# Runs of 2 KB in the stack transfers, a second residual buffer, and tensors laid out by partition, in a gated cross-attention block

## The chip, the cores and the metric

One core of a Trainium2 chip. The metric is the device time of one execution in microseconds: 2594.0 before the change, the median of 3 runs from 2593.01 to 2596.64.

## The reference

Batch 32, 256 tokens, width 512, 16 heads of 32, hidden width 1536, all in float32. Cut to what is computed:

```python
def rope(x): ...        # pairs (x0, x1) -> (x0*cos - x1*sin, x1*cos + x0*sin), by token and pair
q = rope(layernorm(x) @ Wq.T);  k = rope(ctx @ Wk.T);  v = ctx @ Wv.T      # 16 heads of 32
s = where(mask & causal, q @ k.T / sqrt(32), -inf)
x = x + tanh(g_xattn) * (softmax(s) @ v @ Wo.T + bo)
n = layernorm(x)
x = x + tanh(g_ffn) * ((silu(n @ wg.T) * (n @ wu.T)) @ wd.T)   # wg, wu, wd: integers / 127
```

## The kernel before, in words

There are two phases, each a block of instruction streams written by hand, one in order for each engine, tied together by semaphores. `attention_phase` makes x + gate*(attention) for all 32 batch rows and stores it to `x2_dram`; `ffn_phase` loads it back and makes the output. Only the attention phase is reordered by the change; the second phase is touched in the layout of its loads and stores (L894, L898).

To keep float32 precision, each matmul operand is split into a rounded part (`_hi`) and the rest (`_lo`), and a product is three matmuls: hi*hi, hi*lo, lo*hi. For the scores this is done with one matmul a head: a stack of 96 partitions holds, for q, hi, hi, lo of the 32 features of a head, and for k, hi, lo, hi. The stacks are filled by DMAs from `t_hi` and `t_lo`, SBUF to SBUF (`stack_half`, L245 to L258): for k and q each, two halves of 8 heads, each in six DMAs of 128 KB (three parts, even and odd features), 24 a row. Semaphores count a half (`stacked[name][half]`), and `score` waits for a half before its first head.

The attention loop is a software pipeline. Each engine runs `body(b)`, with 16 steps s, one a head, and in body(b) there are together: the scores and the softmax of row b, the q and v projections of row b+1, the output projection of row b-1 (steps 8 to 11), and the transposes of x and the k projection of row b+2 (steps 12 to 15). TensorE's order is in `body` of its stream; before each piece of a projection it waits for its operand: `project_along("o", b-1, ...)` for `out_split`, all four groups of it, `project_across("k", b+2, ...)` for `ctx_split`, `transpose_x` for `xn_ready`.

GpSimd (POOL) has, in `body(b)`, in this order: rope of k (b+1), first half; `split_out(b-1, 2)` (L343); rope of k, second half; `residual(b-1)` (L337: x plus gate*bo, written over x_res, waiting for the DMA of x_res); rope of q, first half; `split_out(b-1, 3)`; rope of q, second half; `inverse_std(b+2)` (L305); `normalise(b+2, t)` twice (L312, from x_raw into xn); `split_ctx(b+2)` (L299). A rope (L321 to L329) is two adds, a rounding copy into `t_hi`, and a subtraction into `t_lo`. The copy into `t_hi` waits until the stack transfers that read the old contents have landed.

SyncE (SP) issues every DMA of the phase, in this order in `body(b)`: second stack half of row b, k and then q (after the scores of row b-1 are all made); x and ctx of row b+2; the residual's x of row b-1, into the one x_res, after the store of x2 of row b-2 has landed; first stack half of row b+1, k and then q; the mask; the store of x2 of row b-1. A wait on SP holds all DMAs behind it.

VectorE does the rope products, masks and scores, statistics, and `add_residual(b-1, t)` at steps 10 and 12 (L590); ScalarE the exponentials, and rounding copies.

In the old layout the projected features stand in tiles 2u+odd (u: which 8 heads), with partition = pair*8 + head of the eight. So one stack DMA reads one tile's 128 partitions with 256 floats (1 KB) each and writes 16 partitions.

Of the kernel before, what the change touches and what calls it, by code (L numbers as in the profile page):

```python
# [15 lines left out]
P = 128  # L16
# [11 lines left out]
STACK_DMAS = 6  # L28
HALF_HEADS = H // 2
ROPE_BASE = 10000.0  # L30
BIG = 1.0e30
# [42 lines left out]
def attention_phase(nc, x, ctx_t, mask, g_xattn, wq_t, wk_t, wv_t, wo_t, bo, cos, sin, causal, ident, x2_dram):  # L74
# [4 lines left out]
    with ExitStack() as ctx:  # L79
# [33 lines left out]
        rope_sin = sb("rope_sin", [P, 2, 2, S])  # L113
        t_hi = {n: sb(f"{n}t_hi", [P, KT, S], F32R) for n in "qk"}
        t_lo = {n: sb(f"{n}t_lo", [P, KT, S], F32R) for n in "qk"}
        stack = {n: sb(f"{n}_stack", [STACK, H, S], F32R) for n in "qk"}
# [35 lines left out]
        ctx_split = sem("ctx_split")  # L152
        res_loaded = sem("res_loaded")
        res_ready = sem("res_ready")
# [32 lines left out]
        x2_ready = sem("x2_ready")  # L187
        x2_stored = sem("x2_stored")

# [14 lines left out]
        @block.sync  # L204
        def _(sp):
            for dst, src in ((identity, ident), (cos_sb, cos), (sin_sb, sin), (causal_sb, causal)):
                sp.dma_start(dst[:], src).then_inc(consts_loaded, 16)
            sp.dma_start(gate[:, :], g_xattn.to_broadcast([P, 1])).then_inc(consts_loaded, 16)
            sp.dma_start(gate_bo[:, :], bo.to_broadcast([P, D])).then_inc(consts_loaded, 16)

            def load_weight(n):
                if n >= 2:

                    sp.wait_ge(weight_split, n - 1)
                rows = list(weights.values())[n].rearrange("(k p) n -> p k n", p=P)
                sp.dma_start(w_stage[n % 2], rows).then_inc(weight_loaded[n], 16)

            def load_x(b):
                if b.exists:
                    tokens = x[b.row].rearrange("(t p) d -> p t d", p=P)  # L220

                    sp.wait_ge(xn_ready, b.count(TT, 0))
                    sp.dma_start(x_raw[:, :, :], tokens).then_inc(x_loaded, 16)

            def load_residual(b):
                if b.exists:
                    tokens = x[b.row].rearrange("(t p) d -> p t d", p=P)

                    sp.wait_ge(x2_stored, b.count(16, 0))
                    sp.dma_start(x_res[:, :, :], tokens).then_inc(res_loaded, 16)  # L230

            def load_ctx(b):
                if b.exists:
                    features = ctx_t[b.row].rearrange("(k p) s -> p k s", p=P)

                    sp.wait_ge(ctx_split, b.count(1, 0))
                    sp.dma_start(ctx_raw[:, :, :], features).then_inc(ctx_loaded, 16)

            def load_mask(b):
                if b.exists:  # L240
                    keys = mask[b.row:b.row + 1, :].to_broadcast([P, S])

                    sp.wait_ge(pad_ready, b.count(1, 0))
                    sp.dma_start(mask_int[:, :], keys).then_inc(mask_loaded, 16)

            def stack_half(name, b, u):

                if b.exists:

# [3 lines left out]
                    parts = {"q": (t_hi["q"], t_hi["q"], t_lo["q"]), "k": (t_hi["k"], t_lo["k"], t_hi["k"])}[name]  # L253
                    for block_no, src in enumerate(parts):
                        for odd in range(2):
                            row = block_no * DH + odd * DH // 2
                            sp.dma_start(stack[name][row:row + DH // 2, HALF_HEADS * u:HALF_HEADS * (u + 1), :].bitcast(F32),
                                         src[:, 2 * u + odd, :].bitcast(F32)).then_inc(stacked[name][u], 16)  # L258

            def store_x2(b):  # L260
                if b.exists:
                    tokens = x2_dram[b.row].rearrange("(t p) d -> p t d", p=P)
                    sp.wait_ge(x2_ready, b.count(TT, TT))
                    sp.dma_start(tokens, x_res[:, :, :]).then_inc(x2_stored, 16)
# [22 lines left out]
            sp.wait_ge(x2_stored, 16 * B)  # L287

        @block.gpsimd
        def _(pool):  # L290
# [16 lines left out]
            def normalise(b, t):  # L307
                if b.exists:

                    pool.wait_ge(x_transposed, b.count(2, 0))  # L310
                    pool.wait_ge(rstd_ready, b.count(1, 1))
                    nc.gpsimd.tensor_scalar(xn[:, t, :], x_raw[:, t, :], moments[:, t, 0:1], rstd[:, t:t + 1],  # L312
                                            ALU.subtract, ALU.mult).then_inc(xn_ready, 1)

            def rope(name, b, u):

                if b.exists:
                    tiles = slice(2 * u, 2 * u + 2)
# [10 lines left out]
                    nc.gpsimd.tensor_tensor(t_lo[name][:, tiles, :], rope_sum[:, u, :, :], t_hi[name][:, tiles, :].bitcast(F32),  # L329
                                            ALU.subtract).then_inc(rope_split[name], 1)  # L330

            def residual(b):

                if b.exists:
                    pool.wait_ge(gate_bo_ready, 2)
                    pool.wait_ge(res_loaded, b.count(16, 16))
                    nc.gpsimd.tensor_tensor(x_res[:, :, :], x_res[:, :, :], gate_bo[:, :].unsqueeze(1).to_broadcast([P, TT, D]),  # L337
                                            ALU.add).then_inc(res_ready, 1)
# [128 lines left out]
        def _(dve):  # L467
# [117 lines left out]
            def add_residual(b, t):  # L585
                if not b.exists:
                    return
                dve.wait_ge(res_ready, b.count(1, 1))
                dve.wait_ge(projected["o"], b.count(TT, t + 1))
                nc.vector.scalar_tensor_tensor(x_res[:, t, :], proj_ps[t][:, :], gate[:, 0:1], x_res[:, t, :],  # L590
                                               ALU.mult, ALU.add).then_inc(x2_ready, 1)
# [57 lines left out]
        def _(pe):  # L649
# [61 lines left out]
            def transpose_x(b, u):  # L711
# [5 lines left out]
                for k in range(2):  # L717
                    for t in range(TT):
                        at = (k * TT + t) * P
                        last = nc.tensor.transpose(tr_ps[:, at:at + P], xn[:, t, (2 * u + k) * P:(2 * u + k + 1) * P],  # L720
                                                   identity[:, :])
# [81 lines left out]
def ffn_phase(nc, x2_dram, g_ffn, w_ffn, ident, out_dram):  # L803
    with ExitStack() as ctx:
# [75 lines left out]
        def _(sp):  # L880
# [9 lines left out]
            def load(b):  # L890
                if b.exists:

                    sp.wait_ge(y_stored, (b + -1).count(16, 0))
                    sp.dma_start(x2[:, b.c, :, :], x2_dram[b.row].rearrange("(t p) d -> p t d", p=P)).then_inc(x2_loaded[b.c], 16)  # L894

            def store(b):
                sp.wait_ge(y_ready, b.count(TT, TT))
                sp.dma_start(out_dram[b.row].rearrange("(t p) d -> p t d", p=P), x2[:, b.c, :, :]).then_inc(y_stored, 16)  # L898

# [291 lines left out]
def tables():  # L1191

    theta = (1.0 / np.float32(ROPE_BASE) ** (np.arange(0, DH, 2, dtype=np.float32) / np.float32(DH))).astype(np.float32)
    angle = (theta[:, None] * np.arange(S, dtype=np.float32)[None, :]).astype(np.float32)
    cos = np.repeat(np.cos(angle), HALF_HEADS, axis=0).astype(np.float32)
    sin = np.repeat(np.sin(angle), HALF_HEADS, axis=0).astype(np.float32)
    seen = np.tril(np.ones((S, S), bool))
# [41 lines left out]
```

## Time and profile before

| what | value |
|---|---|
| median of the runs | 2594.0 us |
| the profiled execution | 2592.91 us, span 2591.1, mean granted clock 0.976 |
| TensorE (PE) busy | 2381.0 us, 92% |
| VectorE (DVE), ScalarE (ACT), GpSimd (POOL) busy | 57%, 44%, 34% |
| DMA | 223.52 MB in 180867 packets; 135808 under 2 KB |
| chain that ended last | PE 42%: L1129 28%, L1141 13%; it goes back to the start of the second phase only |

How to read it: shares of busy time are averages over both phases. A slice table shows the attention phase in the first 22 of 40 slices, with DMA at 0.6 to 0.8, and the feed-forward phase in the rest, where DMA is below 0.1. "Granted clock" is the share of TensorE's full clock. A gap ahead of an instruction is given with what ended it; "issue" means that the profile shows nothing for it.

### The profile page before, as it was taken

How to read it: one execution, taken by the hardware profiler on the slowest of the kernel's cores; microseconds unless marked ns; L12 is line 12 of the kernel's file. 1: busy time of each engine (PE TensorE's matmuls, PEld its weight loads, DVE VectorE, ACT ScalarE, POOL GpSimd, SP SyncE). 2: the span in 40 equal slices, each digit the busy share in tenths (PEclk: the TensorE clock that was granted, in tenths of full speed). 3: DMA queues.
4: the chain of work that ended last, by engine and by line, in shares of the span. 5: the costliest groups of instructions: out<-in, count | busy, mean ns of one | idle time of the engine just before them, and what ended most of it. 6: DMA issues, size and time to landing. Idle time of an engine off the chain costs nothing. (4 is left out here: it accounts for less than half of the span.)

```text
span 2591.1 us, 51224 instructions
## 1 busy us (share of the span) xinstructions
PE 2381.0 (92%) x17786; PEld 2126.0 (82%) x17786; DVE 1474.6 (57%) x4769; ACT 1133.8 (44%) x3691; POOL 873.5 (34%) x838
## 2 busy tenths in 40 slices
PE   3989889998989898988996899999999999999999
PEld 3777777787878787777774789999999999999998
DVE  3656566666566665656563745555555555555554
ACT  1556555555555565656564622222222222222222
POOL 5566665656565666666561000000000000000000
PEclk9999999999999999999997899999999999999999
DMA  6778787777877787878783400000000000010000
GB/s 152 114 119 139 122 139 120 134 135 117 135 117 141 121 139 115 140 119 138 120 121 70 162 34 33 21 29 34 34 33 34 33 18 34 33 34 34 33 28 22
DMA packets 180867, 223.52 MB, mean 86 GB/s; under 512 B 16512, under 2 KB 135808, under 8 KB 180608
## 3 DMA queue, kind: packets, MB, share of 16 engines
q1 hardware_dynamic: 180608, 220.20, 45.8%
q8 instruction: 146, 2.39, 0.4%
q14 instruction: 113, 0.93, 0.2%
HBM read 85.92 MB, written 33.55 MB: 46 GB/s over the span
## 5 line engine op out<-in xcount | busy, mean ns | idle before, releaser
L1129 PE MATMUL gu_ps<-ffn_xt_hi,ffn_hi 128*128 128x256 f32 x3072 | 500.1, 285 | 8.2 <-issue 4.8
L1129 PE MATMUL gu_ps<-ffn_xt_lo,ffn_hi 128*128 128x256 f32 x3072 | 493.1, 283 | 0.0
L390 ACT ACTIVATE prob<-prob,neg_max 128x128 f32<-128x128 f32 (+1 forms) x1024 | 454.6, 448 | 87.5 <-DVE neg_max L547 85.1
L945 ACT ACTIVATE th<-gu_ps 128x256 f32<-128x256 f32 x384 | 148.0, 385 | 765.6 <-PE gu_ps L1129 765.6
L1129 PEld LDWEIGHTS gu_ps<-ffn_xt_hi,ffn_hi 128*128 128x128 f32 x3072 | 444.2, 191 | 38.9 <-issue 9.2
L1039 DVE SCALAR_TENSOR_TENSOR silu<-th,gu_ps 128x256 f32<-128x256 f32 x384 | 161.7, 421 | 493.2 <-ACT th L945 493.2
L1129 PEld LDWEIGHTS gu_ps<-ffn_xt_lo,ffn_hi 128*128 128x128 f32 x3072 | 423.8, 191 | 0.0
L405 ACT ACTIVATE probt<-probt_ps 128x384 f32<-128x384 f32 x384 | 188.8, 492 | 465.0 <-PE probt_ps L750 463.1
L925 POOL TENSOR_TENSOR ffn_rstd<-ffn_var_eps,ffn_minus_half 128x2 f32<-128x2 f32 x32 | 22.7, 709 | 1093.9 <-DVE ffn_var_eps L1021 1093.9
L547 DVE CUSTOM_DVE_ANT_0 prob<-score_ps,mask_sb 128x128 f32<-128x128 f32 (+1 forms) x1024 | 319.5, 349 | 23.4 <-PE score_ps L735 21.9
L1141 PE MATMUL down_ps<-ffn_hi,hid_lo 128*128 128x512 f32 x768 | 304.7, 397 | 0.0
L1141 PE MATMUL down_ps<-ffn_hi,hid_hi 128*128 128x512 f32 x768 | 302.4, 394 | 0.4 <-DVE hid_lo L1052 0.4
L750 PE MATMUL probt_ps<-identity,prob 128*128 128x128 f32 x1536 | 268.2, 285 | 4.5 <-ACT probt L405 2.9
L321 POOL TENSOR_TENSOR rope_sum<-rope_sum,rope_sin 128x256 f32<-128x256 f32 x256 | 203.7, 816 | 117.3 <-DVE rope_sin L500 117.3
L390 ACT ACTIVATION_READ_ACCUMULATOR prob<-prob,neg_max 128x1 f32 x1024 | 194.9, 190 | 0.0
L674 PE MATMUL proj_ps<-ctx_hi,wk_hi 128*128 128x256 f32 x512 | 157.8, 308 | 38.9 <-issue 38.9
L582 DVE TENSOR_TENSOR out_sb<-out_ps,rcp_across 128x256 f32<-128x256 f32 x128 | 54.3, 424 | 230.2 <-ACT rcp_across L428 230.2
L343 POOL TENSOR_TENSOR ot_lo<-out_sb,ot_hi 128x256 fp32r<-128x256 f32 x128 | 93.9, 733 | 242.4 <-ACT ot_hi L439 241.7
L750 PEld LDWEIGHTS probt_ps<-identity,prob 128*128 128x128 f32 x1536 | 163.3, 144 | 6.4 <-ACT probt L405 4.0
L704 PE MATMUL proj_ps<-wo_hi,ot_hi 128*128 128x512 f32 x256 | 117.3, 458 | 51.8 <-issue 51.8
L1052 DVE TENSOR_TENSOR hid_lo<-hid,hid_hi 128x256 fp32r<-128x256 f32 x384 | 162.9, 424 | 1.5 <-ACT hid_hi L950 0.6
L674 PE MATMUL proj_ps<-xnt_hi,wq_hi 128*128 128x256 f32 x512 | 153.8, 300 | 9.7 <-DVE rope_sin L500 9.7
(103 smaller groups left out, 5186.3 us busy)
## 6 DMA issues: line engine op xcount, KB each, us to landing
k_stack<-kt_hi SPq DMA_DIRECT2D x256, 128.0 KB, 4.6
q_stack<-qt_hi SPq DMA_DIRECT2D x256, 128.0 KB, 5.5
x_raw<-in_x SPq DMA_DIRECT2D x32, 512.0 KB, 8.6
ctx_raw<-in_ctx_t SPq DMA_DIRECT2D x32, 512.0 KB, 9.5
k_stack<-kt_lo SPq DMA_DIRECT2D x128, 128.0 KB, 4.7
q_stack<-qt_lo SPq DMA_DIRECT2D x128, 128.0 KB, 6.2
x_res<-in_x SPq DMA_DIRECT2D x32, 512.0 KB, 10.2
x_scratch<-x_res SPq DMA_DIRECT2D x32, 512.0 KB, 2.8
```

The costliest lines, as they stand in the source:

```text
L321: last = nc.gpsimd.tensor_tensor(rope_sum[:, u, odd, :], rope_sum[:, u, odd, :], rope_sin[:, u, 1 - odd, :], ALU.add)
L390: last = nc.scalar.activation(prob[:, h % 4, lo:hi], prob[:, h % 4, lo:hi], ACT.Exp, bias=neg_max[:, h % 4, t:t + 1], scale=-1.0, accum_ou ...
L405: nc.scalar.activation(probt[:, h % 8, :], probt_ps[:, 0:3 * P], ACT.Copy).then_inc(probt_copied_act, 1)
L547: last = nc.vector.tensor_tensor_reduce(out=prob[:, n, lo:hi], in0=score_ps[h % 2][:, lo:hi], in1=mask_sb[:, b.c, lo:hi], scale=-SCALE, sc ...
L674: last = nc.tensor.matmul(proj_ps[u][:, tile * S:(tile + 1) * S], wt[:, k, cols], mv[:, k, :], start=(i == 0), stop=(i == len(steps) - 1))
L704: last = nc.tensor.matmul(proj_ps[t][:, :], st[:, k, t * P:(t + 1) * P], mv[:, k, :], start=(i == 0), stop=(i == n - 1))
L750: last = nc.tensor.transpose(probt_ps[:, k * P:(k + 1) * P], prob[:, h % 4, k * P:(k + 1) * P], identity[:, :])
L945: nc.scalar.activation(th[:, k % 2, :], gu_ps[k % 3][:, 0:S], ACT.Tanh, scale=0.5 * DEQ).then_inc(tanh_done, 1)
L1039: nc.vector.scalar_tensor_tensor(silu2[:, k % 2, :], th[:, k % 2, :], 1.0, gu_ps[k % 3][:, 0:S], ALU.add, ALU.mult).then_inc(silu_done, 1)
L1052: nc.vector.tensor_tensor(hid_lo[:, k % 3, :], hid[:, k % 2, :], hid_hi[:, k % 3, :].bitcast(F32), ALU.subtract).then_inc(hid_split, 1)
L1129: last = nc.tensor.matmul(gu_ps[k % 3][:, w * S:(w + 1) * S], weights[:, k, w, i * P:(i + 1) * P], xt[:, b.c, i, :], start=(n == 0), stop= ...
L1141: last = nc.tensor.matmul(down_ps[b.c][t][:, :], hid_part[:, k % 3, t * P:(t + 1) * P], weights[:, k, WD, :], start=(k == 0 and n == 0), s ...
```

## The change

The order of features in the projected q and k becomes: partition = half of the heads, pair, head within a group of four; then even or odd; then u, which of two groups of four. Tables and weights are permuted on the host to match. `t_hi` and `t_lo` become [128, odd, u, S]; a head half is 64 partitions, and the two u lie side by side, so a stack DMA reads 64 partitions with 2 KB each. A stack half now needs both rope halves (u = 0 and 1), and the copy into `t_hi` waits for both stack halves of the row before. x_res becomes two buffers, its load is issued a row earlier, and its semaphores are doubled. `normalise` writes x_raw in place, xn goes, and the load of x waits for the transposes. x, ctx, x2, output and the attention weights are laid out in DRAM so that a partition's part is one run.

```diff
-        x_res = sb("x_res", [P, TT, D])
-        xn = sb("xn", [P, TT, D])
+        x_res = sb("x_res", [P, 2, TT, D])
...
-        t_hi = {n: sb(f"{n}t_hi", [P, KT, S], F32R) for n in "qk"}
+        t_hi = {n: sb(f"{n}t_hi", [P, 2, 2, S], F32R) for n in "qk"}
...
             def load_x(b):
-                    sp.wait_ge(xn_ready, b.count(TT, 0))
-                    sp.dma_start(x_raw[:, :, :], tokens).then_inc(x_loaded, 16)
+                    sp.wait_ge(x_transposed, b.count(2, 0))
+                    sp.dma_start(x_raw[:, :, :], x[b.row]).then_inc(x_loaded, 16)
             def load_residual(b):
-                    sp.wait_ge(x2_stored, b.count(16, 0))
-                    sp.dma_start(x_res[:, :, :], tokens).then_inc(res_loaded, 16)
+                    sp.wait_ge(x2_stored[b.c], (b + -2).half_count(16))
+                    sp.dma_start(x_res[:, b.c, :, :], x[b.row]).then_inc(res_loaded[b.c], 16)
...
-            def stack_half(name, b, u):
+            def stack_half(name, b, half):
-                    sp.wait_ge(rope_split[name], b.count(2, u + 1))
-                    sp.wait_ge(scored, (b + -1).count(H, 8 * u + 8))
+                    sp.wait_ge(rope_split[name], b.count(2, 2))
+                    sp.wait_ge(scored, (b + -1).count(H, HALF_HEADS * (half + 1)))
...
-                            row = block_no * DH + odd * DH // 2
-                            sp.dma_start(stack[name][row:row + DH // 2, HALF_HEADS * u:HALF_HEADS * (u + 1), :].bitcast(F32),
-                                         src[:, 2 * u + odd, :].bitcast(F32)).then_inc(stacked[name][u], 16)
+                            row = block_no * DH + odd * PAIRS
+                            dst = stack[name][row:row + PAIRS, heads, :].rearrange("r (j u) s -> r j (u s)", u=2)
+                            part = src[P // 2 * half:P // 2 * (half + 1), odd, :, :].rearrange("p u s -> p (u s)")
+                            sp.dma_start(dst.bitcast(F32), part.bitcast(F32)).then_inc(stacked[name][half], 16)
             def body(b):
-                load_residual(b + -1)
+                load_residual(b)
...
             def normalise(b, t):
-                    pool.wait_ge(x_transposed, b.count(2, 0))
                     pool.wait_ge(rstd_ready, b.count(1, 1))
-                    nc.gpsimd.tensor_scalar(xn[:, t, :], x_raw[:, t, :], ...
+                    nc.gpsimd.tensor_scalar(x_raw[:, t, :], x_raw[:, t, :], ...
             def rope(name, b, u):
-                    pool.wait_ge(stacked[name][u], b.count(16 * STACK_DMAS, 0))
+                    for half in range(2):
+                        pool.wait_ge(stacked[name][half], b.count(16 * STACK_DMAS, 0))
-                    nc.gpsimd.tensor_copy(t_hi[name][:, tiles, :], rope_sum[:, u, :, :]).then_inc(rope_added[name], 1)
+                    nc.gpsimd.tensor_copy(t_hi[name][:, :, u, :], rope_sum[:, u, :, :]).then_inc(rope_added[name], 1)
...
             def load(b):
-                    sp.dma_start(x2[:, b.c, :, :], x2_dram[b.row].rearrange("(t p) d -> p t d", p=P)).then_inc(x2_loaded[b.c], 16)
+                    sp.dma_start(x2[:, b.c, :, :], x2_dram[b.row]).then_inc(x2_loaded[b.c], 16)
...
-        "x": c(x), "ctx_t": c(np.asarray(ctx_1024).transpose(0, 2, 1)), "mask": c(mask_BxS2_if1),
+        "x": c(np.asarray(x).reshape(B, TT, P, D).transpose(0, 2, 1, 3)),
+        "ctx_t": c(np.asarray(ctx_1024).transpose(0, 2, 1).reshape(B, KT, P, S).transpose(0, 2, 1, 3)), "mask": c(mask_BxS2_if1),
```

## Rows read from the trace of the kernel before

**Rows 1.** Windows: attention turns, feed-forward, one turn of each kind, two short stretches.

```profile
core 0: us, PE busy (x) PEld busy (x) DVE busy (x) ACT busy (x) POOL busy (x), PEclk, DMA share, GB/s
131.60:1312.90 1181.30, 1064.64 (x8513) 916.25 (x8513) 733.64 (x2829) 689.10 (x2465) 737.86 (x701) 0.98 0.78 129
1520.00:2570.00 1050.00, 1050.00 (x7452) 982.04 (x7452) 561.08 (x1413) 284.49 (x780) 20.72 (x30) 1.00 0.09 31
256.94:298.45 41.51, 37.30 (x304) 32.16 (x305) 25.55 (x102) 24.56 (x89) 26.00 (x26) 1.00 0.80 131
722.31:764.61 42.30, 37.49 (x305) 32.14 (x305) 26.11 (x102) 24.60 (x89) 26.45 (x26) 1.00 0.79 129
764.61:806.74 42.13, 38.88 (x305) 33.47 (x305) 26.32 (x102) 24.64 (x89) 26.38 (x26) 0.96 0.80 129
690.60:694.00 3.40, 3.40 (x19) 3.40 (x18) 0.00 (x0) 0.44 (x2) 0.00 (x0) 0.52 0.41 154
765.60:769.00 3.40, 3.40 (x13) 2.82 (x12) 0.79 (x5) 1.42 (x6) 3.19 (x4) 0.53 1.09 137
```

**Rows 2.** TensorE's waits in the attention turns: us in total, times, longest.

```profile
PE proj_ps L704 <- issue: 49.4, 29, 1.9
PE proj_ps L674 <- issue: 34.6, 28, 1.7
PE tr_ps L720 <- DVE xnt_lo L496: 23.3, 28, 0.9
...
PE out_ps L772 <- DVE rcp_wide L573: 1.6, 6, 0.4
```

**Rows 3.** TensorE timeline: start, us, line, tiles, idle ahead and its releaser.

```profile
689.95 0.36 PE L674 MATMUL proj_ps<-ctx_hi,wk_hi 128*128 128x256 f32 x1 [1.71 <-issue]
...
733.71 0.36 PE L674 MATMUL proj_ps<-ctx_hi,wk_hi 128*128 128x256 f32 x1 [1.71 <-issue]
...
738.69 0.63 PE L720 MATMUL tr_ps<-identity,xn 128*128 128x128 f32 x4 [0.88 <-DVE xnt_lo L496]
...
764.61 0.47 PE L704 MATMUL proj_ps<-wo_hi,ot_hi 128*128 128x512 f32 x1 [1.87 <-issue]
```

**Rows 4.** POOL timeline in the same columns, 731 to 776 us.

```profile
731.26 2.35 POOL L299 TENSOR_TENSOR ctx_lo<-ctx_raw,ctx_hi 128x1024 fp32r<-128x1024 f32 x1
...
746.18 0.61 POOL L327 CAST kt_hi<-rope_sum 128x512 fp32r<-128x512 f32 x1
...
757.79 2.38 POOL L337 TENSOR_TENSOR x_res<-x_res,gate_bo 128x1024 f32<-128x1024 f32 x1 [4.75 <-DMA x_res<-in_x]
...
763.78 0.73 POOL L343 TENSOR_TENSOR ot_lo<-out_sb,ot_hi 128x256 fp32r<-128x256 f32 x1
...
767.17 1.28 POOL L329 TENSOR_TENSOR qt_lo<-rope_sum,qt_hi 128x512 fp32r<-128x512 f32 x1
768.40 0.72 POOL L305 TENSOR_TENSOR rstd<-var_eps,minus_half 128x2 f32<-128x2 f32 x1
...
773.43 2.39 POOL L299 TENSOR_TENSOR ctx_lo<-ctx_raw,ctx_hi 128x1024 fp32r<-128x1024 f32 x1
```

**Rows 5.** POOL's waits in the attention turns: the residual's.

```profile
POOL x_res L337 <- DMA x_res<-in_x: 129.3, 28, 5.1
```

**Rows 6.** Stack issues on SP; their landing; GB/s in 40 slices of 737 to 757.

```profile
737.54 1.20 SPq L257 DMA_DIRECT2D k_stack<-kt_hi  x2
...
745.46 1.27 SPq L257 DMA_DIRECT2D q_stack<-qt_lo  x2
...
DMA to landing us min/median/max: 3.3/5.6/6.6
...
GB/s 0 0 0 80 203 217 143 125 168 107 133 111 139 115 146 111 137 115 137 123 127 127 139 119 117 141 127 145 125 260 324 369 360 346 367 389 352 102 25 29
```

**Rows 7.** DVE timeline in the same columns.

```profile
758.24 2.09 DVE L573 COPY rcp_wide<-row_rcp 128x256 f32<-128x256 f32 x1
...
764.32 0.22 DVE L491 TENSOR_SCALAR var_eps<-moments 128x2 f32<-128x2 f32 x1
```

More of the change, by code:

```diff
@@ L29 @@
 HALF_HEADS = H // 2
+PAIRS = DH // 2
 ROPE_BASE = 10000.0
@@ L113, in attention_phase @@
         rope_sin = sb("rope_sin", [P, 2, 2, S])
-        t_hi = {n: sb(f"{n}t_hi", [P, KT, S], F32R) for n in "qk"}
-        t_lo = {n: sb(f"{n}t_lo", [P, KT, S], F32R) for n in "qk"}
+        t_hi = {n: sb(f"{n}t_hi", [P, 2, 2, S], F32R) for n in "qk"}
+        t_lo = {n: sb(f"{n}t_lo", [P, 2, 2, S], F32R) for n in "qk"}
         stack = {n: sb(f"{n}_stack", [STACK, H, S], F32R) for n in "qk"}
@@ L152, in attention_phase @@
         ctx_split = sem("ctx_split")
-        res_loaded = sem("res_loaded")
+        res_loaded = [sem(f"res_loaded{c}") for c in range(2)]
         res_ready = sem("res_ready")
@@ L187, in attention_phase @@
         x2_ready = sem("x2_ready")
-        x2_stored = sem("x2_stored")
+        x2_stored = [sem(f"x2_stored{c}") for c in range(2)]
         CONSTS = 6
@@ L214, in load_weight @@
                     sp.wait_ge(weight_split, n - 1)
-                rows = list(weights.values())[n].rearrange("(k p) n -> p k n", p=P)
-                sp.dma_start(w_stage[n % 2], rows).then_inc(weight_loaded[n], 16)
+                sp.dma_start(w_stage[n % 2], list(weights.values())[n]).then_inc(weight_loaded[n], 16)
             def load_x(b):
                 if b.exists:
-                    tokens = x[b.row].rearrange("(t p) d -> p t d", p=P)
-                    sp.wait_ge(xn_ready, b.count(TT, 0))
-                    sp.dma_start(x_raw[:, :, :], tokens).then_inc(x_loaded, 16)
+                    sp.wait_ge(x_transposed, b.count(2, 0))
+                    sp.dma_start(x_raw[:, :, :], x[b.row]).then_inc(x_loaded, 16)
             def load_residual(b):
                 if b.exists:
-                    tokens = x[b.row].rearrange("(t p) d -> p t d", p=P)
-                    sp.wait_ge(x2_stored, b.count(16, 0))
-                    sp.dma_start(x_res[:, :, :], tokens).then_inc(res_loaded, 16)
+                    sp.wait_ge(x2_stored[b.c], (b + -2).half_count(16))
+                    sp.dma_start(x_res[:, b.c, :, :], x[b.row]).then_inc(res_loaded[b.c], 16)
             def load_ctx(b):
                 if b.exists:
-                    features = ctx_t[b.row].rearrange("(k p) s -> p k s", p=P)
                     sp.wait_ge(ctx_split, b.count(1, 0))
-                    sp.dma_start(ctx_raw[:, :, :], features).then_inc(ctx_loaded, 16)
+                    sp.dma_start(ctx_raw[:, :, :], ctx_t[b.row]).then_inc(ctx_loaded, 16)
             def load_mask(b):
@@ L286, in _ @@
             body(Batch(B))
-            sp.wait_ge(x2_stored, 16 * B)
+            for c in range(2):
+                sp.wait_ge(x2_stored[c], 16 * B // 2)
         @block.gpsimd
@@ L308, in normalise @@
                 if b.exists:
-                    pool.wait_ge(x_transposed, b.count(2, 0))
                     pool.wait_ge(rstd_ready, b.count(1, 1))
-                    nc.gpsimd.tensor_scalar(xn[:, t, :], x_raw[:, t, :], moments[:, t, 0:1], rstd[:, t:t + 1],
+                    nc.gpsimd.tensor_scalar(x_raw[:, t, :], x_raw[:, t, :], moments[:, t, 0:1], rstd[:, t:t + 1],
                                             ALU.subtract, ALU.mult).then_inc(xn_ready, 1)
@@ L317, in rope @@
                 if b.exists:
-                    tiles = slice(2 * u, 2 * u + 2)
                     pool.wait_ge(rope_read[name], b.count(2, u + 1))
@@ L323, in rope @@
                     last.then_inc(rope_added[name], 1)
-                    pool.wait_ge(stacked[name][u], b.count(16 * STACK_DMAS, 0))
+                    for half in range(2):
+                        pool.wait_ge(stacked[name][half], b.count(16 * STACK_DMAS, 0))
                     pool.wait_ge(rope_added[name], b.count(4, 2 * u + 1))
-                    nc.gpsimd.tensor_copy(t_hi[name][:, tiles, :], rope_sum[:, u, :, :]).then_inc(rope_added[name], 1)
+                    nc.gpsimd.tensor_copy(t_hi[name][:, :, u, :], rope_sum[:, u, :, :]).then_inc(rope_added[name], 1)
                     pool.wait_ge(rope_added[name], b.count(4, 2 * u + 2))
-                    nc.gpsimd.tensor_tensor(t_lo[name][:, tiles, :], rope_sum[:, u, :, :], t_hi[name][:, tiles, :].bitcast(F32),
+                    nc.gpsimd.tensor_tensor(t_lo[name][:, :, u, :], rope_sum[:, u, :, :], t_hi[name][:, :, u, :].bitcast(F32),
                                             ALU.subtract).then_inc(rope_split[name], 1)
@@ L335, in residual @@
                     pool.wait_ge(gate_bo_ready, 2)
-                    pool.wait_ge(res_loaded, b.count(16, 16))
-                    nc.gpsimd.tensor_tensor(x_res[:, :, :], x_res[:, :, :], gate_bo[:, :].unsqueeze(1).to_broadcast([P, TT, D]),
+                    pool.wait_ge(res_loaded[b.c], b.half_count(16))
+                    nc.gpsimd.tensor_tensor(x_res[:, b.c, :, :], x_res[:, b.c, :, :], gate_bo[:, :].unsqueeze(1).to_broadcast([P, TT, D]),
                                             ALU.add).then_inc(res_ready, 1)
@@ L589, in add_residual @@
                 dve.wait_ge(projected["o"], b.count(TT, t + 1))
-                nc.vector.scalar_tensor_tensor(x_res[:, t, :], proj_ps[t][:, :], gate[:, 0:1], x_res[:, t, :],
+                nc.vector.scalar_tensor_tensor(x_res[:, b.c, t, :], proj_ps[t][:, :], gate[:, 0:1], x_res[:, b.c, t, :],
                                                ALU.mult, ALU.add).then_inc(x2_ready, 1)
@@ L719, in transpose_x @@
                         at = (k * TT + t) * P
-                        last = nc.tensor.transpose(tr_ps[:, at:at + P], xn[:, t, (2 * u + k) * P:(2 * u + k + 1) * P],
+                        last = nc.tensor.transpose(tr_ps[:, at:at + P], x_raw[:, t, (2 * u + k) * P:(2 * u + k + 1) * P],
                                                    identity[:, :])
@@ L1231 @@
     d = {n: nc.dram_tensor(f"in_{n}", a.shape, mybir.dt.from_np(a.dtype), kind="ExternalInput").ap() for n, a in arrays.items()}
-    x2_dram = nc.dram_tensor("x2_scratch", (B, S, D), F32, kind="Internal").ap()
-    out = nc.dram_tensor("out_y", (B, S, D), F32, kind="ExternalOutput").ap()
+    x2_dram = nc.dram_tensor("x2_scratch", (B, P, TT, D), F32, kind="Internal").ap()
+    out = nc.dram_tensor("out_y", (B, P, TT, D), F32, kind="ExternalOutput").ap()
     attention_phase(nc, d["x"], d["ctx_t"], d["mask"], d["g_xattn"], d["wq_t"], d["wk_t"], d["wv_t"], d["wo_t"], d["bo"],
@@ L1237 @@
     r = run_bass_kernel_spmd(nc, [{f"in_{n}": a for n, a in arrays.items()}], core_ids=[0])
-    return r.results[0]["out_y"]
+    return np.asarray(r.results[0]["out_y"]).transpose(0, 2, 1, 3).reshape(B, S, D)
```

18 lines of the change are left out of this document (10 added, 8 removed).

## The prediction

> **What bounds the kernel now.** I read first how the span divides by stage. In the long attention stretch TensorE is busy 1064.64 of 1181.30 us at a mean granted clock of 0.98; in the feed-forward stretch it is busy in all of 1050 us at 1.00 [rows 1]. So the second phase has no idle time to win, and the first has 116.7 us of it, over 28 repetitions of 42.19 us. I call such a repetition a turn: it runs from the output projection of one batch row to that of the next.
>
> Next, who ended TensorE's idle time [rows 2]: 49.4 us ahead of the output projection O (L704), 34.6 us ahead of the key projection K (L674), 23.3 us ahead of the second transposes of x, the rest small. For O and K the view says "issue": it names no releaser. The two timelines together name it. POOL's ot_lo ends at 763.78+0.73=764.51 and O starts at 764.61; POOL's ctx_lo ends at 731.26+2.35=733.61 and K starts at 733.71 [rows 3, 4]; in all 28 turns the distance is 0.1 us for both. So both are waits on POOL: `split_out(b-1, 3)` in front of O and `split_ctx(b+2)` in front of K.
>
> Why is POOL late, being idle over a third of the time? Its timeline has one large hole before these operations: the residual add x_res starts at 757.79 after 4.75 us of waiting for the DMA of x_res [rows 4], 129.3 us in 28 turns, 4.6 each [rows 5]. That load is queued behind twelve stack transfers and the loads of x and ctx. The transfers land from 737.54+3.3=740.8 to about 746.1+6.6=752.7, eleven steps of 1.08 us [rows 6]. POOL is in order, so the q rope, ot_lo, x normalisation and ctx_lo all stand behind this wait.
>
> **The change, part by part, for one turn.** I take the turn of [rows 3, 4]; without its wait TensorE would start O at 764.61-1.87=762.74.
>
> *Residual in two buffers.* The load for row b is now issued a whole turn ahead of its add, so POOL's 4.75 us wait goes. The add then starts when POOL gets there, at 757.79-4.75=753.04, and ot_lo ends 4.75 earlier, at 759.8, about 3 us before TensorE wants it. The O wait goes wholly: 49.4 us.
>
> K is the second gate. After ot_lo, POOL does q's second rope (to 767.17+1.28=768.45, that is 3.94 us), rstd, two normalisations and ctx_lo [rows 4]. Started at 759.8 the rope ends at 763.7. Then rstd must wait for DVE's var_eps, which ends at 764.32+0.22=764.54 [rows 7] and hangs on nothing behind O. From the start of rstd at 768.40 to the end of ctx_lo at 775.82 is 7.4 us, so ctx_lo ends at 772.0 and K may start at 772.1. When would TensorE be there? In the turn before, from O at 722.31 [rows 1], it reached K after 733.71-722.31-1.71=9.69 us of its own work; from 762.74 that is 772.4. POOL makes it by 0.3 us. I leave 0.1 us of wait per turn: 34.6-2.8=31.8 us, and the same wait of 1.7 us once more in the turn after the stretch.
>
> *The clock.* Turns come in two kinds: at 1.00 TensorE is busy about 37.30 us, at 0.96 about 38.88 [rows 1]; 12 of the 28 show 0.96, and the 1.00 turns lie between 37.25 and 37.52. In each, one short stretch runs at 1.2 instead of 2.4 GHz, straight after one of the two waits: at 765.60 after the O wait of 1.87, at 690.60 after a K wait of 1.71 [rows 1, 3]. The feed-forward stretch, without waits, holds 2.4 GHz. With both waits gone I expect none: 12 x (38.88-37.30) = 19.0 us. What stays is the transposes' wait (23.3/28 = 0.83 a turn [rows 2]), no drop follows it.
>
> *Stack transfers.* As many transfers (24 a turn) and bytes (128 KB); 2 KB runs instead of 1 KB, read from 64 partitions instead of 128. Is the run length what makes them slow? While stacks move, the rate is 107 to 168 GB/s; the x and ctx loads behind them, ctx in runs of 1 KB too, move 324 to 389 [rows 6]. So it is not the run; the 16 destination partitions are the likelier limit, and they stay. No row has the new shape, so I bound it: 0.37 us (128 KB at 350 GB/s) to 2.16 (twice today's, if half the source partitions halve the rate); I take 1.08. Between these ends nothing changes for TensorE up to some 1.3 us: no stack is among its waits [rows 2], and DMA is busy 0.78 x 42.19 = 32.9 us a turn, against a new turn of 38.8.
>
> The half-stacks now need both halves of the rope. On SP, q's first stack waits for rope_split of q's second half, 763.7 by the sum above against 763.83 for the first half today: no change; mask load and x2 store are queued behind it, wanted later. For k nothing moves, since SP's wait for the scores ends later anyway. On POOL, the first kt_hi, at 746.18 now, must wait for the sixth of the k stacks issued from 737.54: it lands at 740.8+5x1.08=746.2, at the latest 6.6 us, the longest landing, after its issue (0.6 us apart: at about 740.7), at 747.3 [rows 4, 6]. So 0 to 1.2 us are added. Queued behind it on POOL are k's rope, the residual add and q's rope up to ot_lo, and DVE's first cosine product of q waits for this k rope too. The 3 us won on ot_lo cover it; without them it would lengthen the turn by as much. I take nothing.
>
> *Normalising x in place* removes POOL's wait for the transposes and gives load_x one instead; SP comes to that load after q's last stack, issued at about 746.1 [rows 6], the transposes are made by 739.3 [rows 3]: nothing. It moves no instruction. *Strided writes of t_hi and t_lo*: x_res with a broadcast operand costs 2.38/1024 = 2.3 ns an element, plain ctx_lo 2.39/1024 the same [rows 4]: nothing; if each half cost a quarter more, 0.2 us an operation. *Layout by partition* gives x, ctx, x2, output and weights longer runs. Loads that already move 350 GB/s and are hidden gain nothing; the first x2 load, once exposed, and the weight loads at the start may give 0 to 2 us. I take 0.
>
> *A cost.* DVE's copy rcp_wide took 2.09 us at 758.24, where x_res ran on POOL until 760.17 [rows 4, 7]; TensorE waited for it only 1.6 us in all [rows 2]. With POOL earlier, the same copy of the next head group (about 767.4) falls into the two normalisations, then at 765.5 to 769.6. Bounds: nothing, or 2.09 less a free copy (some 0.3) = 1.8 us a turn, 50 us. The row says that such a blocked copy cost TensorE nothing, since work is queued ahead; here the next scores wait for the masks behind the copy. I take 0.2 us: 5.6 us. The Trainium skill (SBUF — State Buffer, "Who interferes with whom") says that DVE in a two-port mode and GpSimd share a port pair under an exclusive lock, and whoever comes second waits the whole instruction; the 2.09 us agree, and by it alone the cost would lie toward 1.8 a turn and the time at 2541.
>
> **Sum.** 49.4 + 31.8 + 1.7 + 19.0 - 5.6 = 96.3 us off the profiled execution of 2592.9 (its span of 2591.1 and 1.8 around it): 2592.9-96.3 = 2496.6; the median shown, 2594.0, is 1.1 above the profiled one and well inside 0.2%. I say 2496. A turn becomes (1181.3-94.6)/28 = 38.8 us.
>
> **Rivals.** (a) *POOL stays the gate at K.* The 0.3 us of slack is thin: if var_eps comes later or kt_hi's new wait is not covered, K's 31.8 us stay, and with them some drops (3 of 12 followed K): 2496+32+5 = 2533. For it: POOL's chain is contiguous. Against: in the 0.96 turns K's wait is already near 0.2.
> (b) *The stacks become slower, and DMA the bound.* A transfer reads 64 partitions. DMA needs 24 x 1.08 = 25.9 of its 32.9 us a turn, 7.0 for the rest; a turn is 24s+7.0 once that exceeds 38.8, so from s = 1.33 us the gain shrinks and from 1.47 it is a loss. At 1.6 the turn is 45.4: 2594+28x3.2 = 2684; at 2.16 it is 58.8, some 3060. For it: DMA is busy 0.78 of the turns as they are [rows 1], a larger share of shorter ones. Against: reads are spread over four times the partitions of the writes even then. The Trainium skill (DMA: Bandwidth & Descriptors, "Rules for kernel authors") advises one 128-partition transfer in place of two on disjoint halves; no row here shows the halves.
> (c) *The residual wait does not matter*: O then waits for something ready at the same moment, and the time stays about 2593. Against: ot_hi, which ot_lo needs, came in time, since ot_lo had no idle ahead of it [rows 4].
> (d) *More is won*, by faster stacks and an earlier start: about 2470.
>
> **How the numbers follow.** The forecast with its own spread (2476 to 2515: drops left, the DVE lock) 0.70; (a), and lock costs like it, 0.14; (d) 0.06; (b) 0.07; (c) 0.03. The range 2474 to 2540 holds the forecast and (a) and leaves out (b), (c) and most of (d). A measurement of this kernel tells 0.2% from no change, 5 us: faster 0.90, same 0.03, slower 0.07.
>
> **What would show it.** Right: POOL's wait for x_res gone, O and K without idle ahead, no 0.96 turns, turns of 38.5 to 39. (a): K still 0.1 us behind ctx_lo. (b): landings more than 1.3 us apart, score matmuls waiting for stack DMAs. The lock: idle ahead of scores or out_ps for DVE. Wrong altogether: turns still 42 us with POOL's x_res wait gone.

## The result, and the profile after

The changed kernel takes 2489.56 us (median of four runs, 2485.15 to 2490.83) against 2594.8 us before (four runs now, where 2594.0 was the median of three): a ratio of 0.959, with a 95% interval of 0.9575 to 0.9608. The profiled execution took 2485.15 us, its span is 2483.4; against the profiled execution of before that is 107.7 us less.

First the windows of the kernel after, columns as in [rows 1]: the 28 turns, a stretch of the feed-forward stage, and one turn.

```profile
core 0: us, PE busy (x) PEld busy (x) DVE busy (x) ACT busy (x) POOL busy (x), PEclk, DMA share, GB/s
125.50:1209.80 1084.30, 1037.55 (x8515) 899.69 (x8514) 701.25 (x2828) 687.87 (x2464) 739.50 (x701) 1.00 0.76 140
1412.40:2462.40 1050.00, 1050.00 (x7454) 982.08 (x7453) 562.19 (x1413) 284.72 (x781) 20.66 (x30) 1.00 0.08 31
706.58:745.31 38.73, 37.08 (x308) 32.15 (x306) 24.78 (x101) 24.56 (x88) 26.69 (x26) 1.00 0.79 141
```

The 28 turns took 1181.3 us and take 1084.3: 38.72 us each instead of 42.19. All 28 lie between 38.67 and 38.99, at a granted clock of 1.00; the second kind of turn, the one at 0.96 in [rows 1], no longer occurs. The feed-forward stage is what it was. So 97.0 of the 107.7 us are in the turns, 6.1 ahead of the first (the first O is at 125.50 instead of 131.59), 4.5 in the last three rows, and nearly nothing behind them.

Now what TensorE waits for in the 28 turns, answering [rows 2], and what POOL waits for, answering [rows 5]: us in total, times, longest.

```profile
PE tr_ps L716 <- DVE xnt_lo L492: 24.7, 28, 1.2
PE proj_ps L670 <- issue: 13.1, 28, 0.6
PE proj_ps L670 <- DVE rope_sin L496: 9.0, 28, 0.3
...
POOL rstd L303 <- DVE var_eps L487: 29.3, 28, 1.3
POOL kt_hi L323 <- DMA k_stack<-kt_hi: 16.4, 26, 1.2
```

The row for O (49.4 us in [rows 2]) is gone, and so is POOL's x_res (129.3 us in [rows 5]). K, which is L670 now, still waits, 0.46 us in nearly every turn. POOL has two new waits: the new one for the k stacks, and one for DVE's var_eps, which the prediction expected and which is not among POOL's waits before, because POOL came later than DVE.

The timelines of one turn show how close each gate is: POOL first, then DVE and TensorE (start, length, idle ahead).

```profile
703.29 0.78 POOL L339 TENSOR_TENSOR ot_lo<-out_sb,ot_hi 128x256 fp32r<-128x256 f32 x1
...
708.65 1.22 POOL L303 TENSOR_TENSOR rstd<-var_eps,minus_half 128x2 f32<-128x2 f32 x1 [0.95 <-DVE var_eps L487]
709.98 4.15 POOL L308 TENSOR_SCALAR x_raw<-x_raw,moments,rstd 128x512 f32<-128x512 f32 x2
714.09 2.38 POOL L297 TENSOR_TENSOR ctx_lo<-ctx_raw,ctx_hi 128x1024 fp32r<-128x1024 f32 x1
...
708.40 0.17 DVE L487 TENSOR_SCALAR var_eps<-moments 128x2 f32<-128x2 f32 x1
709.20 0.64 DVE L519 CAST ctx_hi<-ctx_raw 128x1024 fp32r<-128x1024 f32 x1
711.26 0.28 DVE L569 COPY rcp_wide<-row_rcp 128x256 f32<-128x256 f32 x1
...
706.58 0.48 PE L700 MATMUL proj_ps<-wo_hi,ot_hi 128*128 128x512 f32 x1
715.51 0.60 PE L716 MATMUL tr_ps<-identity,x_raw 128*128 128x128 f32 x4
716.58 0.36 PE L670 MATMUL proj_ps<-ctx_hi,wk_hi 128*128 128x256 f32 x1 [0.46 <-issue]
```

ot_lo ends at 704.07, 2.5 us ahead of O at 706.58 (2.3 to 2.8 over the turns; it was 0.1 in [rows 3, 4]). ctx_lo ends at 716.47 and K starts at 716.58: the same 0.1 us as before, so POOL still gates K, and ahead of POOL stands var_eps. From the start of rstd to the end of ctx_lo it is 7.82 us, where [rows 4] have 7.42; the difference is rstd itself, 1.22 us instead of 0.72. It ends at 709.87, just behind DVE's cast of ctx_hi, which ends at 709.84.

### The profile page after: what moved, and what is told of

Its sections match the earlier page's. It is cut to its first block and busy times, and to the rows that moved or that the text cites. A ratio compares the mean times of both kernels' runs of the same rounds, so it can differ in the third digit from the quotient of the medians.

```text
span 2483.4 us, 51161 instructions
## 1 busy us (share of the span) xinstructions
PE 2348.2 (95%) x17786; PEld 2105.8 (85%) x17786; DVE 1442.1 (58%) x4769; ACT 1132.6 (46%) x3691; POOL 874.9 (35%) x838
## 5 line engine op out<-in xcount | busy, mean ns | idle before, releaser
L316 POOL TENSOR_TENSOR rope_sum<-rope_sum,rope_sin 128x256 f32<-128x256 f32 x256 | 193.3, 775 | 117.3 <-DVE rope_sin L496 117.3
L670 PE MATMUL proj_ps<-ctx_hi,wk_hi 128*128 128x256 f32 x512 | 155.0, 303 | 16.0 <-issue 16.0
L670 PE MATMUL proj_ps<-xnt_hi,wq_hi 128*128 128x256 f32 x512 | 153.9, 301 | 9.6 <-DVE rope_sin L496 9.6
L1137 PEld LDWEIGHTS down_ps<-ffn_hi,hid_hi 128*128 128x128 f32 x768 | 146.1, 190 | 17.1 <-DVE hid_lo L1048 1.0
```

The lines of the kernel that those rows point to most:

```text
L670: last = nc.tensor.matmul(proj_ps[u][:, tile * S:(tile + 1) * S], wt[:, k, cols], mv[:, k, :], start=(i == 0), stop=(i == len(steps) - 1))
L1137: last = nc.tensor.matmul(down_ps[b.c][t][:, :], hid_part[:, k % 3, t * P:(t + 1) * P], weights[:, k, WD, :], start=(k == 0 and n == 0), s ...
```

## The experiments

**One part alone: two residual buffers.** The kernel before, with nothing but this edit (and the indices that follow from it):

```diff
-                    sp.wait_ge(x2_stored, b.count(16, 0))
-                    sp.dma_start(x_res[:, :, :], tokens).then_inc(res_loaded, 16)
+                    sp.wait_ge(x2_stored[b.c], (b + -2).half_count(16))
+                    sp.dma_start(x_res[:, b.c, :, :], tokens).then_inc(res_loaded[b.c], 16)
...
-                load_residual(b + -1)
+                load_residual(b)
```

> The kernel before with only one part of the change: the residual in two buffers, its load issued a row ahead. Runs of 1 KB, the old layouts and the separate normalised x stay. Theory T1 (POOL's late residual add is the cause): of the 105 us between the medians 2594.8 and 2489.6 it brings the 97 us of the 28 turns (1181.3 to 1084.3), about 2 us of the first O wait and most of the 4.5 us of the last three rows, so 2492 (2488 to 2502), turns of 38.7 to 38.8, all at 1.00. Rival T2 (the 2 KB runs and layouts bring it, the residual is late for another reason): 2594 (2588 to 2600), turns still 42.2.

Measured: 2490.41 us (2489.89 to 2490.75), 0.9616 of before (0.960 to 0.9631). The window of its 28 turns:

```profile
126.93:1212.86 1085.93, 1037.26 (x8516) 899.41 (x8514) 694.59 (x2828) 687.62 (x2464) 740.39 (x701) 1.00 0.88 140
```

and the only wait there that the view puts down to "issue":

```profile
PE proj_ps L675 <- issue: 14.9, 28, 0.7
```

38.78 us a turn, all at clock 1.00, no wait at O. The residual buffers alone bring the turns of the full change to within 0.06 us.

**The same part undone.** The kernel after, with one residual buffer whose load is issued late and waits, as it did, for the store of the row before (its main lines):

```diff
-        x_res = sb("x_res", [P, 2, TT, D])
+        x_res = sb("x_res", [P, 1, TT, D])
...
-                load_residual(b)
+                load_residual(b + -1)
```

> The kernel after with only that part undone: one residual buffer, its load issued late, behind the loads of x and ctx, as in the kernel before; 2 KB runs, layouts and normalising in place stay. T1: the turns go back to about 42.2 with O waits of about 1.9 and drops of the clock, and only the earlier start (about 4 us without the O wait of the first row) is kept: 2590 (2580 to 2597). T2: 2490 (2486 to 2500).

Measured: 2573.41 us (2567.74 to 2575.18), 0.9928 (0.991 to 0.9947). T2 is out by 83 us, but T1's 2590 (at least 2580) was too slow as well. The window of the 28 turns:

```profile
127.75:1298.76 1171.01, 1059.22 (x8513) 911.98 (x8513) 725.51 (x2830) 690.13 (x2467) 738.29 (x701) 0.99 0.70 130
```

and the waits of POOL and TensorE in it:

```profile
POOL x_res L334 <- DMA x_res<-in_x: 106.7, 28, 4.9
...
PE proj_ps L671 <- issue: 46.4, 28, 1.7
PE proj_ps L701 <- issue: 35.2, 29, 1.9
```

The wait for x_res is back with 3.8 us a turn (before: 4.6), O waits again, and 8 of the 28 turns run at 0.96 (before: 12). The residual load stands at the end of the DMA queue, and it lands a little sooner here: the profile page's median from issue to landing is 9.6 us here and 10.2 before, and counted from the first k stack it is 19.3 and 20.0. So the other parts together do bring something while the path goes through that queue, 16 us here (2589.55, the median of before beside these runs, less 2573.41), 10 of them in the turns. Which of these parts makes the load land sooner is not shown, and 5.4 of the 10 us are TensorE's busy time (1064.64 less 1059.22), from four turns fewer at 0.96. Once the load is issued a row ahead they bring nothing that can be told. The parts don't add.

**The layouts and the runs undone, one at a time.** DRAM layouts of before in the kernel after (weights, x, ctx, x2 and output; the loads and stores rearrange, as they did), and, in another kernel, the two rope halves u kept apart in t_hi and t_lo, so that a transfer from the same 64 partitions has runs of 1 KB. One line of each:

```diff
-                sp.dma_start(x_raw[:, :, :], x[b.row]).then_inc(x_loaded, 16)
+                sp.dma_start(x_raw[:, :, :], x[b.row].rearrange("(t p) d -> p t d", p=P)).then_inc(x_loaded, 16)
...
-                            part = src[P // 2 * half:P // 2 * (half + 1), odd, :, :].rearrange("p u s -> p (u s)")
+                            part = src[P // 2 * half:P // 2 * (half + 1), :, odd, :]
```

> The kernel after with the DRAM layouts of before for weights, x, ctx, x2 and output; stacks of 2 KB runs, two residuals and normalising in place stay. If the layouts bring the earlier start (first transposes 1.3 us earlier, later steps up to 4.2 us without the O wait): 2493 to 2494, turns unchanged at 38.7. If they bring nothing: 2489.6. If the longer runs were what makes x and ctx come in time, the turns grow and it is above 2500.

> The kernel after with t_hi and t_lo laid out so that a stack transfer still reads 64 partitions and waits for both halves, but moves runs of 1 KB instead of 2 KB. T1: the run length matters little; transfers land 1.05 to 1.10 us apart, 2489 to 2493, turns 38.7. Rival (the 2 KB runs are what makes room on the queues): steps of 1.3 us or more, residual and x loads later, above 2500.

Measured: 2487.46 us (2485.14 to 2490.11) with the old layouts and 2488.74 (2487.42 to 2489.07) with runs of 1 KB, both inside the spread of the kernel after; the turns are 38.7 us in both. The 1 KB runs still show in the DMA's busy share:

```profile
128.57:1212.73 1084.16, 1037.20 (x8515) 899.36 (x8514) 699.94 (x2828) 689.75 (x2464) 738.68 (x701) 1.00 0.85 140
```

0.85 x 38.72 = 32.9 us of DMA a turn, against 0.76 x 38.72 = 29.4 in the kernel after. A step between two landings, on average over the twelve transfers of a half, is 1.04 us with 2 KB and 1.08 with 1 KB (1.07 in the kernel before). So the long runs save DMA time, 3.5 us a turn, that TensorE does not wait for. POOL does: with 1 KB runs kt_hi waits 26.5 us in the turns instead of 16.4, and the 0.36 us a turn are covered before O and K. The first O came at 126.29 and 128.57 us in these two and at 126.93 with the residual alone, so the 6.1 us won at the start are not the layouts' doing; the one with runs of 1 KB has the loads of the kernel after and is 3 us behind it.

**POOL late without a late DMA.** The kernel after, with dummy adds of 128x1024 on POOL ahead of `split_out(b-1, 3)`, two in one kernel and one in the other:

```diff
+            def fill_time(b):
+                if b.exists:
+                    for n, width in enumerate((512, 512)):
+                        pool.wait_ge(filled, b.count(2, n))
+                        source = gate_bo[:, :].unsqueeze(1).to_broadcast([P, 2, D])
+                        nc.gpsimd.tensor_tensor(fill[:, :, 0:width], source[:, :, 0:width], source[:, :, 0:width], ALU.add).then_inc(filled, 1)
...
+                fill_time(b + -1)
                 split_out(b + -1, 3)
```

> The kernel after with two dummy adds of 128x1024 on POOL (2.4 us each, their result unused) put ahead of split_out(b-1,3) in each turn: POOL is late by 4.8 us, as it was before, but no DMA is late. After, ot_lo ends 2.7 us ahead of O. If lateness of POOL alone is the cause: O waits about 2.0 us, K about 2.0, drops of the clock come back in many turns; turns of 42 to 43.5, 2580 to 2630. If the waits and drops hang on the DMA queue or on SP and not on POOL: 2490 to 2500.

> The same with one dummy add (2.4 us, result unused). O's 2.7 us of slack cover it: O does not wait. At K 0.95 of it hide in POOL's wait for var_eps and the other 1.45 us come on top of the 0.46: K waits 1.9 us in each turn. Without drops of the clock 2489.6 + 28 x 1.45 = 2530; with a drop of 1.58 us in each turn 2574. If POOL's slack is larger than the rows say: 2490.

Measured: 2574.33 us (2567.69 to 2576.34) with two and 2513.52 (2513.25 to 2513.79) with one. One dummy takes 1.92 to 1.94 us, not 2.4, so both are milder than was written, and the times lie below what was expected for lateness of POOL (2580 to 2630, and 2530). With two, the group of the dummies (busy us, mean ns of one, idle before) and the waits of TensorE:

```profile
L343 POOL TENSOR_TENSOR fill<-gate_bo 128x1024 f32<-128x1024 f32 x56 | 107.4, 1917 | 2.2
```

```profile
PE proj_ps L680 <- issue: 47.8, 28, 1.7
PE proj_ps L710 <- issue: 29.6, 28, 1.2
```

and with one, the wait of TensorE:

```profile
PE proj_ps L680 <- issue: 31.0, 28, 1.1
```

Two make POOL 3.8 us late: 2.7 are O's slack (the median over the turns after), 1.1 show at O (29.6 / 28). One is covered at O, as the rows said, and shows at K alone, 1.1 us a turn instead of 0.46. Lateness of POOL, whatever makes it late, brings back the waits of before, though no load is late here. It also fits a number that looked like a coincidence: K's wait is 1.71 us in all 28 turns with two dummies, and in the turns of [rows 3]. Once ot_lo gates O, POOL needs 11.2 to 11.4 us from there to the end of ctx_lo (764.51 to 775.82 in [rows 4]) and TensorE, at a clock of 1.00, 9.5 to 9.7 to K, so in these turns K's wait is no gate of its own: it follows O's.

**More transfers.** The kernel after with 32 instead of 24 stack transfers a turn, the eight additional ones unused; and one with four additional transfers of the same 128 KB to 64 destination partitions instead of 16, also unused (the first edit is of the one, the second of the other):

```diff
+                    for odd in range(2):
+                        row = STACK + odd * PAIRS
+                        dst = stack[name][row:row + PAIRS, heads, :].rearrange("r (j u) s -> r j (u s)", u=2)
+                        part = t_hi[name][P // 2 * half:P // 2 * (half + 1), odd, :, :].rearrange("p u s -> p (u s)")
+                        sp.dma_start(dst.bitcast(F32), part.bitcast(F32)).then_inc(stacked[name][half], 16)
...
+                    for odd in range(2 if name == "k" else 0):
+                        part = t_hi[name][P // 2 * half:P // 2 * (half + 1), odd, :, :]
+                        sp.dma_start(spare[P // 2 * odd:P // 2 * (odd + 1), half, :, :], part.bitcast(F32)).then_inc(stacked[name][half], 16)
```

> The kernel after with two more transfers per half-stack (result unused, into 16 free partitions of the stack tile each, 2 KB runs): 32 instead of 24 a turn at 1.05 us each. The prediction's DMA rule: 32 x 1.05 + 7.0 = 40.6 us a turn against 38.7, so 2489.6 + 28 x 1.9 = 2543. By POOL's chain: kt_hi's wait for the stacks grows by about 2.1 us from 0.63; O's slack of 2.7 covers it, at K 1.15 are left, 2522. If DMA time has more room than the rule says and kt_hi's wait does not grow: 2490.

> The kernel after with two more transfers in each half of the k stack (result unused), of the same 128 KB in 64 runs of 2 KB from 64 partitions, but to 64 destination partitions instead of 16. If the 16 destination partitions limit a stack transfer, these land 0.35 to 0.6 us after the one ahead of them against 1.05 for the others, kt_hi's wait grows by about 1, and the time is 2490 to 2498. If the source, the run or a fixed cost of a transfer limits it, they land 1.05 apart too, kt_hi's wait grows by 2.1, and the time is about 2522.

Measured: 2503.88 us (2503.24 to 2504.51) with 32, and 2490.32 (2489.3 to 2491.34) with the wide ones. With 32 transfers, the window of the turns and the waits:

```profile
128.36:1226.82 1098.46, 1039.80 (x8516) 898.83 (x8514) 722.29 (x2828) 691.54 (x2464) 732.08 (x702) 1.00 0.96 165
```

```profile
POOL kt_hi L328 <- DMA k_stack<-kt_hi: 71.3, 28, 3.2
...
PE proj_ps L675 <- issue: 24.2, 28, 1.1
```

The same two views with the wide transfers:

```profile
125.87:1212.31 1086.44, 1037.67 (x8515) 899.93 (x8514) 712.22 (x2828) 689.91 (x2464) 735.82 (x700) 1.00 0.84 154
```

```profile
POOL kt_hi L327 <- DMA spare<-kt_hi: 45.2, 28, 2.3
```

With 32, the time lies between the expectations, 14 us above "more room" (2490) and 18 below POOL's chain (2522). A turn is 39.23 us, not the 40.6 of the DMA rule, though DMA is busy 0.96 of it: 37.7 us, 8.3 more than in the kernel after, 1.03 for each added transfer. What is left for all other traffic is then 29.4 - 24 x 1.03 = 4.7 us, not the 7.0 of the prediction's rule. The 0.5 us of lost time come by POOL: kt_hi waits 2.55 us a turn instead of 0.59, of which 1.05 take the place of the wait for var_eps, and K's wait grows by 0.4. The rest does not reach K: ot_lo's lead on O shrinks by 1.6 us on average (from 2.6 to 1.0), less than the 1.96 that kt_hi's wait grows. The wide transfers settle less than hoped: the time, and a kt_hi wait of 45.2 / 28 = 1.6 us, are those expected if the 16 destination partitions are the limit, but the landings are so only in part. DMA time grows by 0.84 x 38.80 - 29.4 = 3.2 us, 0.8 for each, and in a pair the first lands 0.49 and the second 0.97 us behind its forerunner (medians of 55 pairs). They are cheaper, but not by the factor of two or three that 16 destination partitions as the only limit would give. What limits a stack transfer stays open.

**The last gate moved.** The kernel after with DVE's statistics and variance of x one step earlier; and the same with the second transposes of x behind the key projection's piece of that step instead of ahead of it:

```diff
-                    if s in (6, 7):
-                        statistics(b + 2, s - 6)
+                    if s in (5, 6):
+                        statistics(b + 2, s - 5)
...
-                    if s == 8:
+                    if s == 7:
                         variance(b + 2)
...
-                    if s in (12, 14):
-                        transpose_x(b + 2, (s - 12) // 2)
+                    if s == 12:
+                        transpose_x(b + 2, 0)
...
                         project_across("k", b + 2, s // 2 - 6, s % 2)
+                    if s == 14:
+                        transpose_x(b + 2, 1)
```

> The kernel after with DVE's statistics and variance of x one step earlier (steps 5, 6 and 7 instead of 6, 7 and 8). T1 with var_eps as the last gate: POOL's rstd waits 0.95 us a turn for var_eps and ctx_lo ends 0.1 us ahead of K, which waits 0.46. With var_eps earlier, K has no wait left: 28 x 0.46 = 12.9 off, 2476.5 (2473 to 2481), turns of 38.25. Rival (POOL's own length or another wait sets ctx_lo): 2489.6 (2486 to 2492), turns unchanged.

> The kernel after with the statistics and variance one step earlier and with the second transposes of x put behind the key projection's third quarter instead of ahead of it. After, the second transposes wait 0.87 us a turn for DVE to free tr_ps. If that wait is only one of order: 28 x (0.46 + 0.87) = 37 off, 2452 (2449 to 2460), turns of 37.4. If the query projection then waits for the split of x, which comes 2.6 us later than now: the 0.87 or more come back there, 2470 to 2490.

Measured: 2463.45 us (2462.07 to 2464.89) and **2446.64 us** (2444.15 to 2448.84), 0.944 of before (0.9424 to 0.9455): faster than both kernels. So var_eps was the last gate of K, and the transposes' wait was one of order. The earlier variance brought more than the recorded idle: 20 us in the turns, where 28 x 0.46 = 12.9 were expected. Its timeline at K, to be read beside the rows of the kernel after shown above:

```profile
704.67 0.60 PE L716 MATMUL tr_ps<-identity,x_raw 128*128 128x128 f32 x4
705.03 0.37 PE L670 MATMUL proj_ps<-ctx_hi,wk_hi 128*128 128x256 f32 x1
```

Without a wait K starts 0.36 us behind the start of the transposes, while they still count as busy for another 0.24. In the kernel after it started 1.07 behind them with 0.46 recorded. A wait costs the recorded idle and the lost overlap: 0.71 here, that is 0.46 + 0.25. The window of the turns and the one wait left in the faster of the two:

```profile
126.49:1172.44 1045.95, 1028.42 (x8516) 900.19 (x8514) 745.40 (x2828) 691.44 (x2464) 728.44 (x701) 1.00 0.79 145
```

```profile
PE proj_ps L670 <- DVE rope_sin L496: 16.7, 28, 0.6
```

A turn is 37.36 us. The query projection now waits 0.6 us for DVE instead of 0.3, so a quarter of a microsecond of the transposes' 0.87 came back there.

## Why the prediction was right, and which of its terms were not

The mechanism held: POOL's wait for the residual made ot_lo late, and with it O and K. The residual alone (2490.41) and the dummies on POOL (2574.33) show it from both sides. Of the signs named for it, x_res without a wait, O without idle, no turns at 0.96 and turns of 38.5 to 39 came; K without idle did not. The forecast was 2496; the parts of its sum came out as follows, against the profiled executions (107.7 us instead of 96.3). That it came so close is in part luck: K brought 11 us less than was taken, while O, the lock, the start and the last rows brought more.

*O*, taken at 49.4: that idle is gone, the first row's 1.9 included, and each of its 29 waits also gave back the overlap of about 0.24 us: 7 us more than taken. The step that failed is reading recorded idle as the whole price of a wait.

*K*, taken at 31.8 + 1.7 with 0.1 us left a turn: 0.46 are left, 34.6 - 13.1 = 21.5 gone in the turns and 1.3 in the one behind them. The chain was right (rstd behind var_eps, ctx_lo 0.1 us ahead of K), but the 0.3 us of slack in it were not there. The term from rstd to ctx_lo was undersized, 7.4 taken and 7.8 measured, because rstd now runs beside DVE's cast; var_eps ends 1.99 us behind O, where 1.80 were taken (764.54 less 762.74), and rstd starts 0.08 later still. TensorE's own way from O to K was oversized: 9.69 came from a turn with a wait, and without one, in the kernel with the earlier variance, it is 9.29.

*The clock*, 19.0: all 12 turns at 0.96 are gone, as predicted. The first row was not counted: 98 to 131.6 us ran at 0.92 and now runs at 1.00, worth about 33.6 x 0.08 = 2.7 us by estimate. This is no sure part of the change: from 98 us to the first O the clock is 1.00 with the late residual put back and 0.90 with 32 transfers, where no load is late. In the last rows, where TensorE waits for other engines, the clock differs from kernel to kernel (0.88 here, 0.85 before) and TensorE's busy time fell by about 3 us.

*The lock*, a cost of 5.6: it did not appear. The copy rcp_wide that was to fall into the normalisations does fall there, at 711.26, and takes 0.28 us; the one that is held, up to 1.3 us, runs beside POOL's qt_lo, and no matmul waits for it. The Trainium skill (SBUF — State Buffer, "Who interferes with whom") says that DVE in a two-port mode and GpSimd take their shared ports as an exclusive lock. The trace agrees for the copies that start beside x_res (1.96 us on average in the kernel before) and beside qt_lo (1.0 after), against 0.28 for a free one. Beside the normalisation it depends on more than the pair of operations. In the kernel after the copy is not held in any of the 28 turns (282 to 283 ns); in the kernel before, 9 of the 20 copies that started beside a normalisation took 0.68 to 0.73 us. One of them, with the POOL row beside it:

```profile
770.85 0.68 DVE L573 COPY rcp_wide<-row_rcp 128x256 f32<-128x256 f32 x1
769.30 4.17 POOL L312 TENSOR_SCALAR xn<-x_raw,moments,rstd 128x512 f32<-128x512 f32 x2 [0.18 <-POOL rstd L305]
```

So the cost was not avoided for a reason that these runs show; what decides whether a copy is held there stays open.

*Taken at nothing, rightly:* the layouts; runs of 2 KB (1.04 us a landing, 1.07 before); kt_hi's new wait, 16.4 / 28 = 0.59 us with 1.2 at the longest, inside the bounds of 0 to 1.2 and covered by O's slack. *Taken at nothing, wrongly:* the start, where the first O came 6.1 us earlier: 2.1 are its own wait, some 2.7 the clock, and 1.3 the loads ahead of the first transposes, which vary that much between kernels.

Of the rivals, (a) held in its mechanism (POOL still gates K) at 0.46 instead of 1.23 us a turn; (b) was further off than thought, since DMA's other work is 4.7 us a turn and not 7.0, which by its own rule puts its threshold at (38.7 - 4.7) / 24 = 1.42 us. That rule leaves out POOL, though: 32 transfers of 1.03 us are as much as 24 of 1.37, below that threshold, and a turn was already 0.5 us longer there. Rival (c) is refuted by the residual alone; (d), some 2470, did not come: the stacks land hardly faster, and the start brought 6.1 us.

One thing stays open: which wait is followed by a drop of the clock. With two dummies every turn has a wait of 1.71 us at K, and 4 of 28 run at 0.96; with the late residual 8, before 12. In the nine kernels whose turns have no wait above 1.2 us, no turn does.

## What to carry to other kernels

When an in-order engine waits for a transfer at the end of a queue, follow everything that stands behind that wait: two gates of TensorE, and the clock drops after them, were one late load, and moving its issue a row ahead was worth nearly all of the gain. Undo each part of a change before crediting it: runs twice as long saved 3.5 us of DMA time a turn, but neither they nor the tidier layouts saved a measurable part of the kernel's time, and all that was changed beside the residual would have looked useful (16 us) with the late load still in place. After the gate is gone, look for the wait that was hidden behind it (var_eps here): two small moves in the written order gave another 43 us.

## What the runs showed of the hardware

A recorded wait of TensorE understates its price: consecutive matmuls start before the one ahead of them ends in the record, and a wait loses that overlap too, 0.25 us beside a recorded 0.46. GpSimd's rstd of 128x2 took 1.22 us beside DVE's cast of ctx_hi and 0.71 without it (mean 0.710 us with the earlier variance), so here a tiny operation carried half a microsecond beside another engine's. Transfers between SBUF partitions with runs of 1 KB and 2 KB land nearly as far apart (1.08 and 1.04 us for 128 KB), while their DMA busy time differs by 3.5 us in 24.
